# Two edge-key lists sorted one after the other, with the first list's rows gathered beside the second's sort, and one-hot blocks from 32 scalar comparisons

## The chip, the cores and the metric

The kernel runs on one core of a Trainium2 chip. The metric is the device time of one execution, in microseconds; the median of three runs stands for the kernel before. Engines are called TensorE (PE in the profile), VectorE (DVE), ScalarE (ACT), GpSimd (POOL) and SyncE (SP).

## What is computed

Cut to what matters:

```python
h = sum(xw * softmax(xw @ W, over the 4 frames))          # x (128,256,64) -> (128,64,64): 8192 nodes x 64
n = layernorm(h)                                          # per node, no weights
scores = (n Wa^T)(n Wb^T)^T * (1 - eye)                   # per sequence of 64 nodes
h = h + (scores @ (n Wu^T + b) / 64) @ Wr^T + n
z = layernorm(h)
# graph attention over M = 8192 nodes: 262144 given edges (src, dst) and one self loop per node
g = z @ W_gat                                             # 4 heads x 4 experts
e = leaky_relu(a_src[src] + a_dst[dst]); alpha = softmax of e over the edges of each dst
agg[dst] += g[src] * alpha                                # + b_gat, layernorm, mean over heads -> 4 scores a node
out = z-mixture: sum over the top 2 of 4 experts, softmax-weighted, of gelu(z W1 + b1) W2 + b2
return h + out
```

The edge indices are drawn between 0 and 16383, while there are 8192 nodes: an edge whose dst is 8192 or more is dropped, and a src of 8191 or more reads node 8191 ("far"). About a quarter of the edges are near and valid (65,720) and a quarter far and valid (65,523).

## The kernel before

**Layout.** 8192 nodes are 64 tiles (TILES) of 128 (P). `xn` and `h` hold 64 tiles of 64 features, `ext` what a node contributes (16 values of g, 4 source logits, 4 destination logits); its first 20 columns go to HBM as `table`, from which edges gather rows of 20.

**The sort.** An edge becomes one 32-bit key, NODE | FAR | dst << 13 | src, read as f32. The 262144 keys stand in `sort[0]` and `sort[1]`, [128, 2048] each, and are sorted bitonically from one into the other by VectorE. `compare` issues a minimum (L1158) and a maximum (L1159). The first 55 stages lie within rows and are issued as four compares of 128x512. Then a level for whole rows, and seven levels (k = 12 to 18) across partitions: ScalarE copies a half with the lane's sign (`turned`), TensorE transposes it (L979), VectorE compares from PSUM, and after the columns' stages a second transposition (L987) brings it back; 668 compares in all. The sequence on each engine is written by hand: `beside(k, part)` says which slots of other work TensorE and ScalarE do behind a level's transposes up (part 0) and down (part 1).

**Beside the sort.** Pooling runs in 16 steps beside the stages in rows: TensorE transposes and multiplies, VectorE takes the maximum and subtracts it (`shift_logits`, L1192 and L1194), ScalarE does the exponential, GpSimd the five sums and products (L527 to L532). GpSimd also checks the inverse (L553), centres and rescales both norms (L543, L549), masks attention's scores (L563) and adds its result (L566, L570). Attention, node and expert slots (`expert_slot`: L947, L955, L958, then a gelu on ScalarE) stand behind transposes; there are 32 experts' slots of 1024 nodes and one that ends the last: 14 beside levels 16 to 18, 19 behind the sort (`LAST_SLOTS`).

**Behind the sort.** The sorted keys go to HBM (`flat`). Counting heads of 128 keys (L1306), then one gather of `cut_words` (L581) gives where each tile's keys begin; `main_at` loads each tile's first 1024 keys (k_main, L593; eight columns of 128 per tile), and what is left over goes to an extra phase (`x_keys` L586, `x_rows` L614: 64 gathers) that runs once here. `window` passes (L601, and 65 counting instructions, L1409) count the far edges of each node.

**The main phase.** 16 batches of 4 tiles, 32 columns of 128 edges each. GpSimd issues 32 gathers a batch (L626) into one of three buffers (`RING`), waiting for `row_free` from the fourth on, and for all experts before batch 1, since two of the buffers are `hidden`, which the experts use. `make_hot` builds the batch's one-hot block in `turned_x` with one instruction of 128x4096 (L1471) from `lanes_row`, a row of lane numbers in PSUM, and each edge's node; `turn_hot` has TensorE transpose it (L1044) and ScalarE copy it. `batch` (L1484 to L1565) is the chain of scans, reductions and products that ends in an add to `state`. `merge` (L1591 to L1640) turns `state` into scores and gates, and sums the experts into `h`; parts of 16, 16, 16, 12 and 4 tiles (`PARTS`) are merged behind batches 3, 7, 11, 14 and 15. The extra phase, four sub-batches of 16 columns, runs ahead of the main batches.

```python
for b in range(N_MAIN):                                   # GpSimd, L618 on
    if b == 1:
        pool.wait_ge(S["expert_ready"], NE * NG)
    if b >= RING:
        pool.wait_ge(S["row_free"], b - RING + 1)
```

## Time and profile before

| | us |
|---|---|
| median of 3 runs | 1558.72 |
| lowest, highest | 1545.98, 1561.3 |
| the profiled execution: device time | 1558.18 |
| the profiled execution: span of the profile | 1556.4 |

The profile is of one execution. A row of the timeline is one instruction, or several alike in a run: its start from the span's start, its duration, engine, line, operation, what it writes and reads, and in brackets how long the engine had been idle ahead of it and what released it. A row of the groups gives busy time and mean duration of one, then the idle time just ahead of these instructions. An instruction's duration can overlap the next one's, so that the distance between two starts is what one costs in a row.

### The profile page before, as it was taken

Reading aid. Unit: us, or ns where it says so; the run is one execution under the profiler, and the core shown is the slowest. Engines: PE = TensorE matmul, PEld = TensorE weight load, DVE = VectorE, ACT = ScalarE, POOL = GpSimd, SP = SyncE. Lnnn points to the kernel's source line nnn. Section 1 sums busy time; section 2 is a strip of 40 time slices with the busy share of each in tenths; the row PEclk is TensorE's granted clock in tenths of the full one; section 3 lists DMA queues with packets and bytes.
Section 4 is the critical chain, followed back from the end, with each engine's and each line's share of the span. In section 5 each row is a group of like instructions: output and inputs, shape, how many; then the busy total and the mean of one; then the engine's idle time right before and its main releaser. Section 6 shows DMA issues by size and latency. Waiting matters only on the chain.

```text
span 1556.4 us, 13087 instructions
## 1 busy us (share of the span) xinstructions
PE 652.7 (42%) x4346; PEld 496.0 (32%) x4346; DVE 1075.5 (69%) x1909; ACT 350.5 (23%) x576; POOL 856.8 (55%) x763
## 2 busy tenths in 40 slices
PE   2444420138874077769999522331311221111221
PEld 2444310026654065446666322221211111111111
DVE  8999997996669988967395266667533733373365
ACT  1111112113322133222222222223211311131131
POOL 2666664453555100000677775577777777777771
PEclk9666665556655566665555555555555555555555
DMA  3111100000000003000111100011100100010000
GB/s 111 41 40 40 49 34 0 0 0 1 1 1 0 0 1 18 1 0 29 21 9 9 9 9 7 7 9 21 9 8 8 22 9 8 9 22 8 9 8 15
DMA packets 47777, 23.48 MB, mean 15 GB/s; under 512 B 28821, under 2 KB 46487, under 8 KB 47332
## 3 DMA queue, kind: packets, MB, share of 16 engines
q0 software_dynamic: 18848, 6.69, 4.8%
q1 hardware_dynamic: 28868, 16.02, 4.1%
q8 instruction: 33, 0.54, 0.1%
q14 instruction: 28, 0.23, 0.0%
HBM read 17.54 MB, written 5.11 MB: 15 GB/s over the span
## 4 chain that ended last, share of the span: by engine, by line
POOL 37%; PE 21%; DVE 21%; issue 18%; ACT 3%; POOLq 0%; DMA 0%; DVEq 0%; ACTq 0%
POOL hidden L626 16%; POOL xn L626 10%; DVE sort L1159 7%; DVE sort L1158 7%; PE pt L958 6%; PE pt L947 6%; POOL arena L528 3%; POOL arena L527 2%; POOL arena L530 2%; POOL arena L563 1%; PE pt L987 1%; POOL xn L553 1%; PE pt L979 1%; POOL h L532 1%; PE pt L912 1%
## 5 line engine op out<-in xcount | busy, mean ns | idle before, releaser
L626 POOL DMA_INDIRECT hidden<-table,src_main x320 | 316.3, 989 | 97.5 <-issue 97.5
L1158 DVE TENSOR_TENSOR sort<-sort 128x512 f32<-128x512 f32 (+1 forms) x306 | 285.1, 932 | 3.6 <-ACT sort L635 1.2
L1159 DVE TENSOR_TENSOR sort<-sort 128x512 f32<-128x512 f32 (+1 forms) x306 | 271.8, 888 | 0.0
L626 POOL DMA_INDIRECT xn<-table,src_main x192 | 190.8, 994 | 79.2 <-issue 58.2
L635 ACT ACTIVATE arena<-pt 128x512 f32<-128x512 f32 (+3 forms) x128 | 74.0, 591 | 196.2 <-PE pt L958 86.7
L1484 DVE TENSOR_TENSOR_SCAN top<-fence,pt 128x128 f32<-128x128 f32 (+1 forms) x20 | 8.4, 418 | 156.8 <-ACT is_end L635 156.8
L947 PE MATMUL pt<-turned_x,w_s 64*128 64x512 f32 x128 | 108.5, 993 | 1.2 <-ACT hidden L723 1.2
L958 PE MATMUL pt<-w_s,hidden 128*128 128x64 f32 x512 | 107.5, 397 | 0.0
L1051 PE MATMUL pt<-ident,packed 128*128 128x128 f32 (+1 forms) x20 | 8.3, 414 | 233.6 <-ACT packed L635 233.6
L958 PEld LDWEIGHTS pt<-w_s,hidden 128*128 128x128 f32 x512 | 101.8, 304 | 12.6 <-issue 12.6
L870 PE MATMUL pt<-tok_w,arena 128*128 128x128 f32 x256 | 59.8, 428 | 109.5 <-ACT arena L635 109.5
L581 POOL DMA_INDIRECT cut_words<-flat,cut_row_i x1 | 1.1, 1133 | 182.3 <-DVE cut_row_i L1314 182.3
L635 ACT ACTIVATE turned_x<-pt 128x1024 bf16<-128x1024 bf16 (+1 forms) x80 | 77.3, 1022 | 94.1 <-PE pt L1044 86.3
L870 PEld LDWEIGHTS pt<-tok_w,arena 128*128 128x128 f32 x256 | 55.7, 330 | 113.8 <-issue 113.8
L1072 PE MATMUL pt<-xn,turned_x 128*128 128x60 bf16 x576 | 32.0, 234 | 127.0 <-DVE xn L1547 127.0
L1051 PEld LDWEIGHTS pt<-ident,packed 128*128 128x128 f32 (+1 forms) x20 | 3.3, 165 | 237.0 <-issue 237.0
L527 POOL TENSOR_TENSOR arena<-arena 128x512 f32<-128x512 f32 x16 | 28.1, 1758 | 91.2 <-ACT arena L654 91.2
L1044 PE MATMUL pt<-ident_b,turned_x 128*128 128x128 bf16 x576 | 60.5, 283 | 26.6 <-DVE turned_x L1471 16.9
L614 POOL DMA_INDIRECT x_rows<-table,x_src x64 | 60.6, 946 | 19.5 <-issue 19.5
L1471 DVE TENSOR_TENSOR turned_x<-pt,sort 128x4096 bf16<-128x4096 f32 x16 | 70.7, 4422 | 0.4
L1072 PEld LDWEIGHTS pt<-xn,turned_x 128*128 128x128 bf16 x576 | 29.5, 127 | 128.4 <-issue 128.4
L1158 DVE TENSOR_TENSOR sort<-pt,sort 128x512 f32<-128x512 f32 x28 | 19.2, 687 | 71.8 <-ACT sort L635 71.8
(327 smaller groups left out, 1576.2 us busy)
## 6 DMA issues: line engine op xcount, KB each, us to landing
arena<-in_x SPq DMA_DIRECT2D x16, 512.0 KB, 3.5
hidden<-table,src_main POOLq DMA_INDIRECT x320, 2.4
xn<-table,src_main POOLq DMA_INDIRECT x192, 2.4
sort<-in_L_ffn_edge_index SPq DMA_DIRECT2D x2, 1024.0 KB, 5.7
out<-h SPq DMA_DIRECT2D x3, 512.0 KB, 3.3
flat<-zeros SPq DMA_DIRECT2D x1, 1280.0 KB
flat<-sort SPq DMA_DIRECT2D x1, 1024.0 KB, 3.8
x_rows<-table,x_src POOLq DMA_INDIRECT x64, 2.4
```

The costliest lines, as they stand in the source:

```text
L527: ch.mark(g.tensor_tensor(tr[:, :, 0:2], lg[:, :, 0:2], lg[:, :, 2:4], ALU.add))
L614: g.indirect_dma_start(x_rows[:, t, :], None, table, bass.IndirectOffsetOnAxis(ap=x_src[:, t:t + 1], axis=0))\
L626: g.indirect_dma_start(rows[b % RING][:, c, :], None, table, bass.IndirectOffsetOnAxis(ap=src_main[:, at:at + 1], axis=0))\
L635: return a.activation(dst, src, ACT.Copy, **kw)
L870: ins = t.matmul(pt[2 * s + 1][:, j * P:(j + 1) * P], frames_t[s][:, j, :], tok_w2[:], start=True, stop=True)
L947: ins = t.matmul(pt[2][:, i * 512:(i + 1) * 512], w1_s[:, e, :], xn2_t[:, first:first + 512], start=True, stop=True)
L958: ins = t.matmul(pt[3][:, i * F:(i + 1) * F], hidden[(j - 1) % 2][:, i * P:(i + 1) * P], w2_s[:, e, :], start=False, stop=(i == GE - 1))
L1044: ins = t.transpose(pt[0][:, j % 2 * 512 + c * P // 2:j % 2 * 512 + (c + 1) * P // 2] .bitcast(BF16), hot[b % 2][:, j * 8 + c, :], ident_b[:])
L1072: ins = t.matmul(sums_at(ph, b, c // ph.per_tile), hot[b % 2][:, c, :], wgt_b[:, c, :], start=(k == 0), stop=(k == ph.per_tile - 1))
L1158: v.tensor_tensor(lesser, lo, hi, ALU.min).then_inc(S["sorted_ops"], 1)
L1159: v.tensor_tensor(greater, lo, hi, ALU.max).then_inc(S["sorted_ops"], 1)
L1471: v.tensor_tensor(hot[b % 2][:, 0:ph.cols], lanes_row.unsqueeze(1).broadcast_to([P, ph.cols, P]), node.unsqueeze(2).broadcast_to([P, ph.co ...
```

## The change

* After 21 of the stages in rows (runs of 64 keys, 84 compares), one minimum and one maximum of 128x1024 split each pair of runs: the lower keys form the list NEAR, the upper ones the list REST, whose keys get the bit LISTED. Far is only marked where dst is valid, so that the near keys, the far ones and the dropped ones sort in this order. Each list has 1024 columns and is sorted by itself (`class List`, `sort_in_rows`, `sort_whole_rows`, `sort_level`): 120 compares in rows, 38 in the whole-row level, 378 in seven levels, 536 a list, of which 520 are of 128x256 and 16 of 128x512.
* Once NEAR is in HBM, its cut words, main keys and sources are worked out (`near` steps), and GpSimd loads rows of batches 0 to 5 (`REST_AFTER`) into seven buffers (`ROWS_OF`: both sort buffers' NEAR halves, `rows2`, two parts of `x_rows`, both `hidden`). Batch 5, the first in `hidden`, waits for all experts.
* Pooling, attention, norms and node work stand beside the 21 stages and NEAR's sort, by `TICKS` and slots. The mask and add of attention and the centring move from GpSimd to VectorE, in quarters, the rescaling to ScalarE (128 copies of 128x64), and the table is written by ScalarE's queue in quarters.
* The experts' 33 slots: 12 ahead of REST's first transposes, then one behind each transposition up and two behind each down; none behind the sort.
* The extra phase runs behind main batch 11 (`EXTRA_AFTER` = 12), and takes, trip by trip, what is left in NEAR, in REST or at REST's far end (`pick_trip`). Its gathers follow batch 11's. The merges of parts 0 to 3 stand ahead of batches 12 to 15, part 4 behind 15.
* `make_hot` issues one comparison of `iota` (bf16, 128x128, in SBUF) against a column of the nodes for each of the batch's 32 columns (16 in the extra phase).

```diff
+    ROWS_OF = (0, 1, 2, 3, 4, 5, 6, 0, 1, 2, 5, 6, 0, 1, 2, 5)
+    EXTRA_AFTER = 12
+    REST_AFTER = 6
-    RING = 3
...
+        EXPERT_ROWS = 12
+        def experts_at(k, part):
+            first = EXPERT_ROWS + 3 * (k - LOG_W - 1) + part
+            return range(first, first + 1 + part)
-        EXPERT = {16: (none, range(0, 2)), 17: (range(2, 5), range(5, 8)), 18: (range(8, 11), range(11, 14))}
-        LAST_SLOTS = range(14, NE * NG + 1)
...
+        def parts_before(b):
+            return range(b - EXTRA_AFTER, b - EXTRA_AFTER + 1) if b < N_MAIN else range(N_MAIN - EXTRA_AFTER, len(PARTS))
...
+            def load_rows(b):
+                buf = ROWS_OF[b]
+                if buf in ROWS_OF[0:b]:
+                    last = max(i for i in range(b) if ROWS_OF[i] == buf)
+                    pool.wait_ge(S["row_free"], last + 1)
+                if b == 5:
+                    pool.wait_ge(S["expert_ready"], NE * NG)
+                for c in range(MC):
+                    at = b * MC + c
+                    g.indirect_dma_start(rows[buf][:, c, :], None, table,
+                                         bass.IndirectOffsetOnAxis(ap=src_main[:, at:at + 1], axis=0))\
+                     .then_inc(S[f"row_in{buf}"], 16)
...
+            for b in range(REST_AFTER):
+                load_rows(b)
+
+            pool.wait_ge(S["list_out"], 32)
+            cut_words_of(2)
...
+            for b in range(REST_AFTER, EXTRA_AFTER):
+                load_rows(b)
+            pool.wait_ge(S["row_free"], 5)
...
             def make_hot(ph, b):
 
                 node = x_node[:, ph.columns(b)] if ph is EXTRA else \
                     node_of.rearrange("p t c -> p (t c)")[:, ph.columns(b)]
-                v.tensor_tensor(hot[b % 2][:, 0:ph.cols], lanes_row.unsqueeze(1).broadcast_to([P, ph.cols, P]),
-                                node.unsqueeze(2).broadcast_to([P, ph.cols, P]), ALU.is_equal)\
-                 .then_inc(ph.sem("hot_ready"), 1)
+                for c in range(ph.cols):
+                    ins = v.tensor_scalar(hot[b % 2][:, c], iota[:], node[:, c:c + 1], None, ALU.is_equal)
+                ins.then_inc(ph.sem("hot_ready"), 1)
...
             make_hot(MAIN, 0)
-            part = 0
-            for b in range(N_MAIN):
+            for b in range(EXTRA_AFTER):
+                batch(c1, MAIN, b, b, b == EXTRA_AFTER - 1)
+            dve.wait_ge(S["trips_ready"], 1)
...
+            make_hot(MAIN, EXTRA_AFTER)
+            dve.wait_ge(S["weights_in"], 16 * N_WEIGHTS)
+            for b in range(EXTRA_AFTER, N_MAIN):
+                for part in parts_before(b):
+                    merge(part, slice(PARTS[part][0], sum(PARTS[part])), PARTS[part][1])
                 batch(c1, MAIN, b, b, b == N_MAIN - 1)
```

**GpSimd's queue around the gathers.** Before, behind the windows, it holds the extra rows (`x_rows`) and then the batches' rows into `xn` and `hidden`:

```order
L611 ISA [waits x_src_ready]
L614 DMA x_rows<-table,x_src 128x20 x64
L626 DMA xn<-table,src_main 128x20 [waits src_ready]
L626 DMA xn<-table,src_main 128x20 x31
L626 DMA hidden<-table,src_main 128x20 [waits expert_ready]
L626 DMA hidden<-table,src_main 128x20 x63
L626 DMA xn<-table,src_main 128x20 [waits row_free]
L626 DMA xn<-table,src_main 128x20 x31
```

Now the rows of batches 0 to 5 (into `sort`, `rows`, `x_rows`, `hidden`) stand behind the first two gathers of cut words and the main keys, and the third gather of cut words, which needs the second list, behind batch 5:

```order
L655 DMA xn<-flat,main_at 128x128 [waits ext_x_ready,main_at_ready]
L634 DMA cut_words<-flat,cut_row_i 65x128 [waits cut_rows_ready]
L647 DMA sort<-table,src_main 128x20 [waits src_ready,table_out]
L647 DMA sort<-table,src_main 128x20 x63
L647 DMA rows<-table,src_main 128x20 x32
L647 DMA x_rows<-table,src_main 128x20 x64
L647 DMA hidden<-table,src_main 128x20 [waits expert_ready]
L647 DMA hidden<-table,src_main 128x20 x31
L634 DMA cut_words<-flat,cut_row_i 65x128 [waits cut_rows_ready,list_out]
L671 DMA xn<-flat,win_i 128x128 [waits win_idx]
L677 DMA x_keys<-flat,extra_at 64x128 [waits extra_at_ready]
```

The rows of batches 0 to 5 now stand ahead of the second list's words, windows (L671) and extra keys (L677).

**TensorE around a level of the sort.** Before, in the last level, 16 transposes down (L987) with three experts' slots behind them:

```order
L987 MATMUL pt<-ident,sort 128x128 [waits sorted_ops]
L987 MATMUL pt<-ident,sort 128x128 x7
L987 MATMUL pt<-ident,sort 128x128 [waits sorted_ops]
L987 MATMUL pt<-ident,sort 128x128 x7
L947 MATMUL pt<-turned_x,w_s 128x512 [waits hidden_ready]
L947 MATMUL pt<-turned_x,w_s 128x512
L955 MATMUL pt<-b_rows,ones_row 128x512 [waits expert_ready]
L958 MATMUL pt<-w_s,hidden 128x64 x8
L947 MATMUL pt<-turned_x,w_s 128x512 [waits hidden_ready]
L947 MATMUL pt<-turned_x,w_s 128x512
L955 MATMUL pt<-b_rows,ones_row 128x512 [waits expert_ready]
L958 MATMUL pt<-w_s,hidden 128x64 x8
```

Now, in a level of the second list, 8 transposes up (L1041) with one slot, then 8 down (L1050) with two:

```order
L1041 MATMUL pt<-ident,sort 128x128 [waits turned]
L1041 MATMUL pt<-ident,sort 128x128 x3
L1064 MATMUL pt<-turned_x,w_s 128x512 [waits hidden_ready]
L1064 MATMUL pt<-turned_x,w_s 128x512
L1072 MATMUL pt<-b_rows,ones_row 128x512 [waits expert_ready]
L1075 MATMUL pt<-w_s,hidden 128x64 x8
L1050 MATMUL pt<-ident,sort 128x128 [waits sorted_ops]
L1050 MATMUL pt<-ident,sort 128x128 x3
L1050 MATMUL pt<-ident,sort 128x128 [waits sorted_ops]
L1050 MATMUL pt<-ident,sort 128x128 x3
L1064 MATMUL pt<-turned_x,w_s 128x512 [waits hidden_ready]
L1064 MATMUL pt<-turned_x,w_s 128x512
```

A level has half the transposes, and its three slots are divided one and two. A slot is issued as before; all seven levels have such slots, and no slot is left behind the last.

**VectorE at the start of the main batches.** Before, two blocks, one instruction each, stand ahead of the first scan:

```order
L1377 CAST extra_at<-extra_f 64x1 [waits x_chain]
L1570 REGISTER_ALU
L1570 COMPARE_AND_BRANCH
L1471 TENSOR_TENSOR turned_x<-pt,sort 128x4096 x2
L1484 SCALAR_TENSOR_TENSOR top<-fence,pt 128x128 [waits fence_done,logits_turned]
L1486 TENSOR_TENSOR top<-top,is_end 128x128 [waits v_chain]
L1491 CAST tops<-pt 128x32x4 [waits top_turned]
```

Now the same two blocks are 64 comparisons:

```order
L1735 TENSOR_TENSOR state<-state,xn 128x64x16 [waits v_chain]
L1736 TENSOR_TENSOR state<-sort 128x64x4
L1747 TENSOR_SCALAR turned_x<-iota,xn 128x128 [waits expert_ready,v_chain]
L1747 TENSOR_SCALAR turned_x<-iota,xn 128x128 x63
L1759 SCALAR_TENSOR_TENSOR top<-fence,pt 128x128 [waits fence_done,logits_turned]
L1761 TENSOR_TENSOR top<-top,is_end 128x128 [waits v_chain]
L1766 CAST tops<-pt 128x32x4 [waits top_turned]
```

## Rows read from the trace of the kernel before

**Rows 1.** The page, part 1: busy time and instructions of each engine.

```profile
PE 652.7 (42%) x4346; PEld 496.0 (32%) x4346; DVE 1075.5 (69%) x1909; ACT 350.5 (23%) x576; POOL 856.8 (55%) x763
```

**Rows 2.** Windows: us, busy of PE, PEld, DVE, ACT, POOL, clock, DMA share, GB/s.

```profile
800.00:880.00 80.00, 75.98 (x212) 47.25 (x211) 37.68 (x94) 18.51 (x22) 60.57 (x64) 0.50 0.10 9
1300.00:1500.00 200.00, 36.13 (x634) 30.57 (x635) 86.83 (x217) 36.69 (x75) 152.83 (x155) 0.53 0.11 11
```

**Rows 3.** The page, part 5: gathers of the main batches on GpSimd.

```profile
L626 POOL DMA_INDIRECT hidden<-table,src_main x320 | 316.3, 989 | 97.5 <-issue 97.5
...
L626 POOL DMA_INDIRECT xn<-table,src_main x192 | 190.8, 994 | 79.2 <-issue 58.2
```

**Rows 4.** Timeline, VectorE: make_hot, a scan, a merge's start, the next make_hot.

```profile
1034.34 4.42 DVE L1471 TENSOR_TENSOR turned_x<-pt,sort 128x4096 bf16<-128x4096 f32 x1
...
1040.14 0.42 DVE L1484 TENSOR_TENSOR_SCAN top<-fence,pt 128x128 f32<-128x128 f32 x1 [1.38 <-ACT is_end L635]
...
1057.62 0.20 DVE L1591 TENSOR_SCALAR sort<-sort 128x64 f32<-128x64 f32 x1
...
1078.90 4.42 DVE L1471 TENSOR_TENSOR turned_x<-pt,sort 128x4096 bf16<-128x4096 f32 x1
```

**Rows 5.** Timeline, VectorE: 512 columns late in the sort; 256 columns behind it.

```profile
710.53 0.68 DVE L1158 TENSOR_TENSOR sort<-sort 128x512 f32<-128x512 f32 x1
711.14 0.68 DVE L1159 TENSOR_TENSOR sort<-sort 128x512 f32<-128x512 f32 x1
...
880.24 0.42 DVE L1455 TENSOR_TENSOR xn<-sort,clamped 128x256 f32<-128x256 f32 x1
880.57 0.42 DVE L1454 TENSOR_TENSOR sort<-ext,sort 128x256 f32<-128x256 f32 x1
```

**Rows 6.** Timeline, VectorE: first compare, and compares beside pooling.

```profile
22.00 1.06 DVE L1158 TENSOR_TENSOR sort<-sort 128x512 f32<-128x512 f32 x1 [0.24 <-DVE heads_under L1149]
...
34.62 1.22 DVE L1194 TENSOR_TENSOR arena<-pt,arena 128x1024 f32<-128x1024 f32 x1
...
39.24 2.84 DVE L1158 TENSOR_TENSOR sort<-sort 128x512 f32<-128x512 f32 x1
...
47.18 1.23 DVE L1194 TENSOR_TENSOR arena<-pt,arena 128x1024 f32<-128x1024 f32 x1
```

**Rows 7.** The page, part 5: minimum from transposed columns, with its idle time.

```profile
L1158 DVE TENSOR_TENSOR sort<-pt,sort 128x512 f32<-128x512 f32 x28 | 19.2, 687 | 71.8 <-ACT sort L635 71.8
```

**Rows 8.** Timeline, TensorE: experts' slots at two clocks, and transposes.

```profile
646.69 3.78 PE L947 MATMUL pt<-turned_x,w_s 64*128 64x512 f32 x4
...
654.54 3.78 PE L947 MATMUL pt<-turned_x,w_s 64*128 64x512 f32 x4
...
672.03 3.68 PE L979 MATMUL pt<-ident,sort 128*128 128x128 f32 x16 [1.72 <-ACT sort L635]
...
679.79 1.98 PE L947 MATMUL pt<-turned_x,w_s 64*128 64x512 f32 x4
...
683.94 1.98 PE L947 MATMUL pt<-turned_x,w_s 64*128 64x512 f32 x4
```

**Rows 9.** Groups of VectorE: the counting of a window pass.

```profile
L1409 DVE TENSOR_SCALAR_CACHE_REDUCE xn<-win_node 128x768 bf16<-128x768 bf16 x65 | 56.8, 947 | 0.0
```

**Rows 10.** Timeline, VectorE: make_hot of two extra sub-batches.

```profile
906.86 2.29 DVE L1471 TENSOR_TENSOR turned_x<-pt,x_node 128x2048 bf16<-128x2048 f32 x1
...
923.61 2.29 DVE L1471 TENSOR_TENSOR turned_x<-pt,x_node 128x2048 bf16<-128x2048 f32 x1
```

**Rows 11.** Timeline, VectorE: the last scan.

```profile
1525.53 0.42 DVE L1484 TENSOR_TENSOR_SCAN top<-fence,pt 128x128 f32<-128x128 f32 x1 [6.62 <-ACT is_end L635]
```

**Rows 12.** Timeline, VectorE: a comparison of lanes against one scalar per partition.

```profile
19.54 0.28 DVE L1137 TENSOR_SCALAR sel<-iota,cut_row 65x128 f32<-65x128 bf16 x1
```

**Rows 13.** Timeline, GpSimd: two gathers that took longer than 0.94.

```profile
771.40 1.04 POOL L614 DMA_INDIRECT x_rows<-table,x_src  x1 [0.30 <-issue]
...
1072.92 1.97 POOL L626 DMA_INDIRECT hidden<-table,src_main  x1 [0.30 <-issue]
```

More of the change, by code:

```diff
@@ L349, in audio_tower @@
         AHEAD_ROWS, AHEAD_UP, AHEAD_DOWN = 1, 1, 1
[L351 to L356 removed]
+        NEAR = List(0, FULL_OPS)
+        REST = List(1, NEAR.end()[0])
         def pairs(ap, s):
             return ap.rearrange("p (a t s) -> p a t s", t=2, s=s)
[L365 to L367 removed]
@@ L368, in audio_tower @@
[L368 to L375 removed]
+        LAG = 8
@@ new lines, in check_inverse, with add_norm @@
+            def check_inverse(q):
+                pool.wait_ge(S["inverse"], 2 * q + 2)
+                g.tensor_tensor(xn[:, quarter(q)], xn[:, quarter(q)], inverse, ALU.mult).then_inc(S["checked"], 1)
+            def add_norm(q):
+                pool.wait_ge(S["n1_done"], q + 1)
+                g.tensor_tensor(h[:, quarter(q)], h[:, quarter(q)], xn[:, quarter(q)], ALU.add)\
+                 .then_inc(S["summed"], 1)
+            for slot in range(ROW_SLOTS + 5):
+                if slot < ROW_SLOTS:
+                    pool_step(slot)
+                q = norm_quarter(slot, 4)
+                if q is not None:
+                    check_inverse(q)
+                q = norm_quarter(slot, 8)
+                if q is not None:
+                    add_norm(q)
@@ new lines, in slot_work, with turned @@
+            def slot_work(slot):
+                attention_slot(slot - LAG)
+                if slot < ROW_SLOTS:
+                    exp_slot(slot)
+                norm_slot(slot)
+                for m in node_groups(slot):
+                    nodes_slot(m)
+            def turned(one, k):
+                cur = one.level_start(k)[1]
+                for i in range(2):
+                    act.wait_ge(S["sorted_ops"], one.ended_rows(k, i))
+                    copy(one.half(1 - cur, i), one.half(cur, i), scale=turn[:, k - LOG_W:k - LOG_W + 1])\
+                        .then_inc(S["turned"], 1)
@@ L1169, in one_half, with ahead @@
                         b[:, :, 0], b[:, :, 1])
-            def ahead(n, lead, step):
+            def ahead(n, lead, step, beside=None):
                 for m in range(n + lead):
@@ L1177, in ahead, with across_halves @@
                         step(1, m - lead)
-            def across_halves(cur):
+                    if m == n // 2 and beside is not None:
+                        beside()
+            def across_halves(one, cur):
                 dve.wait_ge(S["sorted_ops"], max(ended))
-                compare((0, 1), half(cur, 0), half(cur, 1), half(1 - cur, 0), half(1 - cur, 1))
-                return 1 - cur
+                compare((0, 1), one.half(cur, 0), one.half(cur, 1), one.half(1 - cur, 0), one.half(1 - cur, 1))
@@ new lines, in runs, with sort_in_rows @@
+            def runs(whole, dst, k, j):
+                a, b = (buf.rearrange("p (u r a t s) -> p u r a t s", r=2, a=2 ** (k - j - 1), t=2, s=2 ** j)
+                        for buf in (whole, dst))
+                for r in range(2):
+                    if ops:
+                        dve.wait_ge(S["sorted_ops"], ops - 2 if j < k - 1 or r == 1 else ops)
+                    compare((0, 1), a[:, :, r, :, 0], a[:, :, r, :, 1], b[:, :, r, :, r], b[:, :, r, :, 1 - r])
+            def sort_in_rows(one, after):
+                cur, stages = 0, 0
+                for k in range(6, LOG_W):
+                    for j in range(k - 1, -1, -1):
+                        runs(one.whole(cur), one.whole(1 - cur), k, j)
+                        cur = 1 - cur
+                        stages += 1
+                        after(stages)
+                assert (ops, cur) == one.level_start(LOG_W)
@@ L1308, in _ @@
-            dve.wait_ge(S["v_chain"], c1.n)
-            dve.sem_inc(S["heads_split"], 1)
-            dve.wait_ge(S["heads_counted"], 1)
+                    if stages in TICKS:
+                        dense(TICKS.index(stages))
+            assert stages == FULL_STAGES and cur == 1
+            dve.wait_ge(S["sorted_ops"], ops)
+            both = pairs(sort[1][:], RUN)
+            v.tensor_tensor(NEAR.whole(0).rearrange("p (a s) -> p a s", s=RUN), both[:, :, 0], both[:, :, 1], ALU.min)\
+             .then_inc(S["sorted_ops"], 1)
```

1208 lines of the change are left out of this document (676 added, 532 removed).

## The prediction

> **What bounds the kernel now.** I read the page's first part, then the windows, then the timelines of three stages. No engine is full over the span: VectorE is busy 69%, GpSimd 55%, TensorE 42% [rows 1]. The windows tell stages apart [rows 2]. Behind the sort (800 to 880 us) TensorE works 76 of 80 us on experts at a granted clock of 0.50, the level of 1.2 GHz, while VectorE has 38. In the main batches (1300 to 1500) GpSimd is busy 153 of 200 and VectorE 87. GpSimd's 153 is not all: each gather of edge rows is followed by an issue gap, so 512 gathers cost (316.3 + 97.5 + 190.8 + 58.2)/512 = 1.295 us each, and 32 of a batch 41.4 [rows 3]. VectorE needs less: a batch's chain runs 17.5 us from scan to last add, make_hot 4.42, then 1.38 idle, 23.3 in all; with a merge of 16 tiles (21.3) behind it, 43.2 [rows 4]. So the main batches go at the pace of the gathers or just under it (four batches: 165.6 of gathers, 113 of VectorE with the merge), and before them VectorE's sort, 668 compares of two rows' halves, sets the time. A whole-row compare of 512 columns starts 0.60 us after the one before, one of 256 columns 0.34 [rows 5]. The sort runs till about 716 us; beside pooling it is held: a step there has period 47.18 - 34.62 = 12.56, of which 8 x 0.60 + 2.39 (shift_logits) is its own and 5.35 is GpSimd, as the 2.84 us compare shows [rows 6].
>
> The change attacks this by letting gathers run beside the second half of the sort. It pays by order: more compares, experts nowhere behind the sort, and all extra work behind batch 11. So I add up the path anew, in four boundaries.
>
> **S1, the first list sorted: 506.** First compare at 22.0 [rows 6] plus one added 128x2048 pass, 2.3: 24.3. 84 compares of 512 columns and two of 1024: 84 x 0.60 + 2.3 + 21 hand-overs of 0.12 = 55.4. First list: 520 x 0.34 + 16 x 0.60 + hand-overs 5.6 = 192 [rows 5]. The 16 shift_logits move with it, 38.3. Both norms' passes over 4096 columns, now with centring on VectorE, 8 x 4.6 and small steps: 44. Attention's mask and add, moved from GpSimd: 16 x (0.60 + 0.35) = 15.2. Held by GpSimd: 16 x 5.35 = 85.6 for the pool steps, and 17.2 for the two passes it keeps, 8192 columns at the same 2.1 ns a column: 103. Waits: before, the 14 hand-overs to transposed columns left VectorE idle 71.8 us, 5.1 each, mostly behind slots on TensorE and ScalarE [rows 7]. Now each moves half as many blocks, and the slots beside the first list are small; I take 1.0 each, 20 for the slots that overrun, 8 for the row level and the first tick, less 8 that overlap: 34. Sum 24.3 + 55.4 + 192 + 38.3 + 44 + 15.2 + 103 + 34 = 506. Bounds: 14 less if the hand-overs cost nothing, 37 more if each stays 5.1 (57 less the 20 counted for slots). The rescaling that moves to ScalarE (128 copies of 128x64) and the table written from ScalarE's queue I put at nothing: ScalarE is busy 23% [rows 1], and the compares of the first list hide them; uncovered, 128 such copies would be some 20.
>
> **S2, the second list sorted: S1 + 311 = 817.** Nothing but experts stands beside it. A slot takes 654.54 - 646.69 = 7.85 us at the low clock and 683.94 - 679.79 = 4.15 at the high one, which came only behind 16 transposes that filled 3.68 us [rows 8]. Twelve slots stand ahead of the first transposes: 12 x 7.85 = 94, with the counting in front 100, more than the 120 compares of 0.34 there (41); then the row level, 16. Each level then has 8 transposes (1.84 us) twice and three slots: 3 x 7.85 + 3.68 = 27.2 on TensorE. VectorE needs 42 compares (15 us) for the lowest level and 66 (23 us) for the highest, and waits for transposes and ScalarE's copies between. So three levels at 27.2, then 27.9, 29.2, 30.5 where both alternate, and 25.6 for the last: 195. The cover of the gathers is this stage: 160 gathers x 1.295 = 207 begin some 22 behind S1 and fit.
>
> **T, the first one-hot block: S2 + 132 = 949.** Here is the hidden cost. Batch 5's 32 gathers wait for all experts, and stand on GpSimd's queue ahead of the second list's cut words, its windows and its extra keys. The last two slots end about 3 behind S2: 3 + 41.4, cut words 3.6, small steps 8; then the window pass: 65 counts of 947 ns overlap to 0.83 each, 54, with loads 60 [rows 9]; sides, decoding and own edges 16. Sum 132.
>
> **X, extra rows landed: T + 317 = 1266.** Batch 0's buffer comes free 24 behind T. Batches 7 to 11 each wait for a buffer and take 42 with it: 210. Then 64 gathers of 1.25 for the extra rows, 80.5, and 2.4 to land. VectorE's batches (12 x 25) hide behind this.
>
> **The end: X + 263 = 1530.** Four extra sub-batches of 16.75 [rows 10], 66 with the shorter first, and 5.7 for starting and decoding the next; batches 12 to 15 with their four large merges ahead of them: make_hot 6.3, three times 21.3 + 6.3 + 17.5 = 135, then 19.1 + 17.4; from there 13.7 to the end, since before the last scan stands at 1525.53 of 1556.4 [rows 11]. Their gathers (4 x 42 behind X) are ahead of use. The chain starts where the merges used to be spread through batches whose pace GpSimd set: this is what is given back.
>
> **The new make_hot** is 32 comparisons of 128 columns against a pointer, in place of one of 4.42. The nearest row is such a comparison on 65 partitions, 0.28 us, of which the last 0.08 overlap the next: 0.20 x 32 = 6.3 [rows 12]. Between half of a 256-column interval, 0.17 (5.4), and no overlap at all (9.0) I take 6.3, since that row has the same operands. Five stand on the path: -5 to +13.
>
> By the Trainium skill (VectorE: DVE Perf Modes) bf16 operands in SBUF can go four columns a cycle; my 5.4 would be the number by it.
>
> Sum: span 1530, and 1.8 around it (1558.2 against 1556.4 for the profiled execution): **1532 us**, 1.7% under the median of 1558.7, whose runs spread from 1546 to 1561. Its profiled run stands at the median.
>
> **Rivals.**
> 1. *The hand-overs keep their price.* The 71.8 us [rows 7] speak for it: the new kernel puts attention and node slots at the same places, with half the compares to cover them. Then S1 is 37 later: 1569. Against it: those waits came from expert slots of 7.85 in threes, and the first list has none. Chance 0.15.
> 2. *Slower: gathers held by the sort.* Each gather beside the second list stands against compares with two operands in SBUF. One gather of batch rows beside merge work took 1.97 and not 0.94 [rows 13]. 160 gathers have 311 - 22 us: from 1.81 each on they end behind S2. At 1.97 + 0.30 = 2.27, they take 363, and the second list's cut words and all behind them come 74 later: 1606. Against it: TensorE paces this list, VectorE is idle a third of it. Chance 0.09.
> 3. *One-hot comparisons hold gathers.* Beside the 12 main batches gathers are the path; if each 6.3 us block stops GpSimd in nine of them, 57 are added: 1589. Against it: the one gather that met a small conversion took 1.04 in place of 0.94 [rows 13]. Chance 0.06.
> The Trainium skill states the mechanism (SBUF — State Buffer, section "SBUF: two separate sides"): while VectorE runs in a fast mode that uses the shared port pair, GpSimd can't write descriptors for its DMAs. By this rule the new form, alone in having such a mode, speaks against the change; the old one with an operand in PSUM leaves GpSimd free.
> 4. *TensorE gets the high clock beside the second list.* Then slots cost 4.15: 12 x 3.7 = 44 fewer before the row level, and levels fall to VectorE's own pace, 36 fewer: 1452. For it: 16 transposes did raise the clock [rows 8]. Against it: now 8 stand there, half as long. Chance 0.15.
> 5. *The lists aren't what the change says.* The inputs have 65,720 near keys, at most 1105 in a tile, all in the first list by the split: one extra trip as before. A second trip would cost 66 + 83. Held for excluded.
>
> **How the numbers follow.** The forecast has 0.55, with an own range of 1500 to 1560 (make_hot -5 to +13, hand-overs -14 to +15, boundaries' small steps 10 either way). The range from 1450 to 1590 takes in rivals 1, 3 and most of 4 and leaves out 2. About 1% (1543 to 1574) is what a measurement of this kernel can tell from no change. Faster by over 1%: 0.15 from rival 4 and three quarters of the forecast, 0.56. Within: the rest of the forecast and most of rival 1, 0.24. Slower: 0.20.
>
> **What the profile after would show.** Last compare of the first list near 506, of the second near 817; first make_hot near 949; 32 comparisons in 6.3; gathers of batch 5 behind the last expert, not beside the sort, and GpSimd free of work between batch 4's rows and then; the extra sub-batches near 1266. The forecast is wrong if TensorE's clock stands at 1.0 in the second list, if gathers beside it exceed 1.8 us, if VectorE's idle time ahead of the transposed compares of the first list is over 30 us, or if batches 6 to 11 need more than 42 us each.

## The result and the profile after

The changed kernel takes 1510.35 us (median of 4 runs, 1501.37 to 1514.38) against 1554.26 for the kernel before (4 runs of the same comparison): a ratio of 0.971, 95% interval 0.964 to 0.978. A second comparison on one chip gave 0.9705 (0.966 to 0.975). The forecast was 1532, 1.7% under the 1558.7 of the runs shown then, and 1.4% under the 1554.3 of this comparison. The sign was right and the size too small: 44 us were gained where 22 to 27 were forecast. The profiled span is 1510.4 where the sum said 1530, so the question is where a sum of 1530 us was 20 too long.

The windows between the forecast's boundaries show it. Columns as in [rows 2]:

```profile
24.00:485.70 461.70, 261.18 (x1153) 216.12 (x1153) 430.04 (x747) 154.54 (x320) 146.30 (x88) 0.59 0.08 23
485.70:603.60 117.90, 96.21 (x266) 59.00 (x265) 63.05 (x184) 24.23 (x30) 80.31 (x78) 0.50 0.11 15
603.60:809.10 205.50, 184.42 (x534) 116.58 (x535) 136.65 (x379) 53.12 (x82) 89.35 (x89) 0.50 0.06 5
809.10:938.30 129.20, 6.28 (x30) 4.71 (x30) 84.04 (x240) 2.51 (x3) 67.96 (x72) 0.50 0.09 13
938.30:1252.60 314.30, 96.39 (x1590) 81.77 (x1590) 193.06 (x800) 82.45 (x148) 221.78 (x226) 0.57 0.09 8
1252.60:1510.40 257.80, 49.86 (x777) 41.05 (x777) 186.19 (x686) 72.00 (x168) 126.97 (x128) 0.52 0.11 14
```

The boundaries are single rows. Timeline of VectorE, where the heads of each sorted list are read (the first row right behind the first list's last compare, the second behind the second's):

```profile
485.77 0.17 DVE L1497 TENSOR_SCALAR head_i<-sort 128x8 int32<-128x8 int32 x1
...
809.13 0.17 DVE L1497 TENSOR_SCALAR head_i<-sort 128x8 int32<-128x8 int32 x1
```

The summary of one line's instructions (duration shortest/median/longest in ns, then the first and last start) gives the other two, the first one-hot comparison at 938.3 and the last gather of extra rows at 1249.3, landed some 2.4 behind its end:

```profile
L1747 DVE TENSOR_SCALAR turned_x<-iota,xn x512: 236/249/493, 938.3 to 1442.7; 128x128 bf16<-128x128 bf16 x171
```
```profile
L693 POOL DMA_INDIRECT x_rows<-table,x_src x64: 940/944/1328, 1168.3 to 1249.3; - x64
```

| stretch | forecast | measured | difference |
|---|---|---|---|
| to the first list sorted | 506 | 485.7 | -20.3 |
| second list | 311 | 323.4 | +12.4 |
| to the first one-hot block | 132 | 129.2 | -2.8 |
| to the extra rows landed | 317 | 314.3 | -2.7 |
| to the end | 263 | 257.8 | -5.2 |

Three of five stretches came within 2.2% of their own length. The first list was 4% shorter than forecast and the second 4% longer. A small difference of large sums is as uncertain as the sums: 1.3% of the span was half of the gain.

The page's groups that answer to [rows 3] and [rows 7], and the waits of 93.7 and 38.3 us that the forecast had called the hidden cost:

```profile
L647 POOL DMA_INDIRECT sort<-table,src_main x192 | 187.7, 978 | 119.8 <-issue 57.9
L647 POOL DMA_INDIRECT hidden<-table,src_main x160 | 156.2, 976 | 142.2 <-ACT arena L705 93.7
...
L1279 DVE TENSOR_TENSOR sort<-pt,sort 128x256 f32<-128x256 f32 x56 | 23.6, 421 | 79.7 <-ACT sort L705 79.6
```
```profile
POOL hidden L647 <- ACT arena L705: 93.7, 1, 93.7
...
DVE cut_less L1522 <- DMA cut_words<-flat,cut_row_i: 38.3, 1, 38.3
```

The first comes from the waits from 600 to 870 us, on GpSimd; the second from those from 809 to 870, on VectorE. GpSimd has loaded the rows of batches 0 to 4 by 720, stands still until the last expert is in (batch 5's first gather starts at 813.5), loads batch 5, and only then fetches the second list's cut words, for which VectorE waits.

A gather took 976 to 1013 ns by the page's groups, as before. The granted clock was 0.50 all through the second list: TensorE stayed at 1.2 GHz.

### The profile page after: what moved, and what is told of

Its sections match the earlier page's. It is cut to its first block, busy times and chain, and to the rows that moved or that the text cites. A ratio compares the mean times of both kernels' runs of the same rounds, so it can differ in the third digit from the quotient of the medians.

```text
span 1510.4 us, 14118 instructions
## 1 busy us (share of the span) xinstructions
PE 695.9 (46%) x4354; PEld 520.2 (34%) x4354; DVE 1109.6 (73%) x3073; ACT 390.8 (26%) x756; POOL 738.8 (49%) x709
## 4 chain that ended last, share of the span: by engine, by line
DVE 39%; PE 25%; POOL 17%; issue 13%; ACT 5%; DMA 2%; POOLq 0%; DVEq 0%; SPq 0%; ACTq 0%
DVE sort L1280 10%; DVE sort L1279 9%; PE pt L1075 6%; PE pt L1064 6%; POOL hidden L647 6%; POOL sort L647 4%; POOL x_rows L693 4%; POOL rows L647 2%; DVE turned_x L1747 2%; DVE arena L1386 1%; DVE arena L1385 1%; PE pt L1041 1%; PE pt L1050 1%; ACT xn L705 1%; ACT turned_x L705 1%
## 5 line engine op out<-in xcount | busy, mean ns | idle before, releaser
L1279 DVE TENSOR_TENSOR sort<-sort 128x256 f32<-128x256 f32 (+1 forms) x522 | 274.5, 526 | 56.9 <-ACT sort L705 52.4
L1280 DVE TENSOR_TENSOR sort<-sort 128x256 f32<-128x256 f32 (+1 forms) x522 | 272.0, 521 | 0.0
L647 POOL DMA_INDIRECT sort<-table,src_main x192 | 187.7, 978 | 119.8 <-issue 57.9
L647 POOL DMA_INDIRECT hidden<-table,src_main x160 | 156.2, 976 | 142.2 <-ACT arena L705 93.7
L1064 PE MATMUL pt<-turned_x,w_s 64*128 64x512 f32 x128 | 120.9, 1097 | 0.0
L647 POOL DMA_INDIRECT rows<-table,src_main x96 | 97.0, 1010 | 29.3 <-issue 29.3
L705 ACT ACTIVATE arena<-pt 64x512 f32<-64x512 f32 (+3 forms) x96 | 57.0, 623 | 140.2 <-PE pt L1075 98.1
L1747 DVE TENSOR_SCALAR turned_x<-iota,xn 128x128 bf16<-128x128 bf16 x512 | 88.3, 282 | 0.6 <-issue 0.2
L1279 DVE TENSOR_TENSOR sort<-pt,sort 128x256 f32<-128x256 f32 x56 | 23.6, 421 | 79.7 <-ACT sort L705 79.6
L647 POOL DMA_INDIRECT x_rows<-table,src_main x64 | 64.8, 1013 | 19.5 <-issue 19.5
L1161 PEld LDWEIGHTS pt<-ident_b,turned_x 128*128 128x128 bf16 x576 | 52.8, 133 | 44.4 <-issue 43.2
```

Source lines behind the costliest of these rows:

```text
L647: g.indirect_dma_start(rows[buf][:, c, :], None, table, bass.IndirectOffsetOnAxis(ap=src_main[:, at:at + 1], axis=0))\
L705: return a.activation(dst, src, ACT.Copy, **kw)
L1064: ins = t.matmul(pt[2][:, i * 512:(i + 1) * 512], w1_s[:, e, :], xn2_t[:, first:first + 512], start=True, stop=True)
L1161: ins = t.transpose(pt[0][:, j % 2 * 512 + c * P // 2:j % 2 * 512 + (c + 1) * P // 2] .bitcast(BF16), hot[b % 2][:, j * 8 + c, :], ident_b[:])
L1279: v.tensor_tensor(lesser, lo, hi, ALU.min).then_inc(S["sorted_ops"], 1)
L1280: v.tensor_tensor(greater, lo, hi, ALU.max).then_inc(S["sorted_ops"], 1)
```

## The experiments

All ran against the kernel before on the same chip; e1 is the changed kernel once more, as base.

**e1, the changed kernel again.**

> The changed kernel without an edit, beside the kernel before on the same chip, as the base of the other runs. Measured so far 0.971 of before (0.964 to 0.978), where the forecast was 0.983. If the boundaries of its profile (first list sorted 495, second 809, first one-hot block 938, extra rows landed 1253, end 1510) come out within 3 us again, the 20 us by which the forecast of the span was too long are real and lie ahead of 495 (10.6) and behind 1253 (5 to 8). If the ratio comes out near 0.983, the miss was the spread of the runs.

Measured: 1508.79 (6 runs), 0.9705 of before. First list 486.5, second 810.6, first scan 952.1 (950.4 in the first profile), end 1511.5. The boundaries repeat within 2 us, so the 20 us are the sum's error and not noise. The expectations of e1 and e5 put the end of the first list at 495 in the first profile. The row shows 485.8: 20 us of the miss lie ahead of it, and 12 come back in the second list.

**e2, the old make_hot in the changed kernel; e3, the new one in the kernel before.**

```diff
-                for c in range(ph.cols):
-                    ins = v.tensor_scalar(hot[b % 2][:, c], iota[:], node[:, c:c + 1], None, ALU.is_equal)
-                ins.then_inc(ph.sem("hot_ready"), 1)
+                v.tensor_tensor(hot[b % 2][:, 0:ph.cols], lanes_row.unsqueeze(1).broadcast_to([P, ph.cols, P]),
+                                node.unsqueeze(2).broadcast_to([P, ph.cols, P]), ALU.is_equal)\
+                 .then_inc(ph.sem("hot_ready"), 1)
```

(e2, which also copies the lanes to PSUM first, once; e3 is the reverse edit in the other kernel.)

> The changed kernel with the old make_hot, one instruction of 128x4096 with the lanes in PSUM. Theory: a block costs 5.34 in its new form (32 x 0.167) against 4.42, and 7 or 8 blocks stand on the path, so this is 5 to 7 us faster than the changed kernel (near 1504). Rival (the Trainium skill's rule that VectorE's fast modes keep GpSimd from writing descriptors): beside the nine or more blocks that gathers run along, each block holds them up to 5 us, and this is 30 to 50 us faster (near 1470), with gathers beside the blocks shorter than now.

> The kernel before with only the new make_hot. Theory: its batches between merges go at the pace of the gathers, 41 us, so a block that is 0.9 longer costs where VectorE sets the pace, in the extra phase and around the merges: 3 to 8 us slower. Rival: the new form holds gathers, in 16 batches that are paced by them: 40 to 80 us slower, and gathers beside the blocks longer than 0.94.

Measured: e2 1506.48, 0.9686 (0.964 to 0.973), 2.3 under e1, which the intervals tell neither from nothing nor from the 5 to 7 expected, but far from the 30 to 50 of the rival. e3 1.0002 (0.997 to 1.003): no difference of more than about 5 us either way; the 3 to 8 expected can't be confirmed, the 40 to 80 are excluded. The blocks themselves are plain. VectorE in the changed kernel and the same place in e2, both with gathers beside the block:

```profile
1349.36 5.39 DVE L1747 TENSOR_SCALAR turned_x<-iota,xn 128x128 bf16<-128x128 bf16 x32
1354.67 0.41 DVE L1759 TENSOR_TENSOR_SCAN top<-fence,pt 128x128 f32<-128x128 f32 x1
```
```profile
1347.90 4.42 DVE L1748 TENSOR_TENSOR turned_x<-pt,xn 128x4096 bf16<-128x4096 f32 x1
1352.23 0.41 DVE L1761 TENSOR_TENSOR_SCAN top<-fence,pt 128x128 f32<-128x128 f32 x1
```

Start to start a block costs 5.31 now and 4.33 in the old form. The last block of the changed kernel has no gather beside it, and costs 5.20:

```profile
1437.66 5.28 DVE L1747 TENSOR_SCALAR turned_x<-iota,xn 128x128 bf16<-128x128 bf16 x32
1442.86 0.41 DVE L1759 TENSOR_TENSOR_SCAN top<-fence,pt 128x128 f32<-128x128 f32 x1
```

Do gathers suffer beside it? GpSimd's timeline at a block that runs from 967.85 to 973.51, then at batch 1's chain, with what VectorE did there:

```profile
967.54 0.94 POOL L647 DMA_INDIRECT sort<-table,src_main  x1 [0.30 <-issue]
968.78 0.95 POOL L647 DMA_INDIRECT sort<-table,src_main  x1 [0.30 <-issue]
970.04 0.94 POOL L647 DMA_INDIRECT sort<-table,src_main  x1 [0.30 <-issue]
...
986.34 1.32 POOL L647 DMA_INDIRECT sort<-table,src_main  x1 [0.30 <-issue]
987.97 1.32 POOL L647 DMA_INDIRECT sort<-table,src_main  x1 [0.30 <-issue]
```
```profile
986.02 0.83 DVE L1819 TENSOR_TENSOR xn<-xn 128x640 f32<-128x640 f32 x1 [0.80 <-ACT xn L705]
987.65 0.82 DVE L1822 TENSOR_TENSOR xn<-xn 128x640 bf16<-128x640 f32 x1 [0.80 <-ACT xn L705]
```

Gathers beside the 32 comparisons take their 0.94; these two, which meet an operation of 0.82 us with two operands in SBUF, take 1.32. From 950 to 1260 us, none of the 55 gathers beside comparisons took over 0.99, while 23 of the 31 beside these two operations took 1.14 to 1.33. So a single long instruction with two such operands delays a gather, by 0.38 here, and the row of short ones does not. By the Trainium skill (SBUF — State Buffer, section "SBUF: two separate sides") a fast mode of VectorE, or a second SBUF operand against a GpSimd operation that reads SBUF, takes the port pair for one instruction at a time. The 1.32 beside the two operations agrees. That each comparison is over in 0.17 us may be why nothing shows; no run here tells whether they take the pair at all.

**e4, batch 5 behind the second list's words.**

```diff
-    REST_AFTER = 6
+    REST_AFTER = 5
```

> The changed kernel with REST_AFTER = 5: batch 5's 32 gathers, which wait for all experts, stand behind the second list's cut words, windows and extra keys. Theory: the 41 us of these gathers stood on the path between the second list and the first one-hot block, VectorE idle 38 of them; all that follows moves ahead by 38 to 41: near 1470, first one-hot block near 898. Rival: what comes next on GpSimd's queue (batch 5, 6, 7) is late instead, since VectorE's windows slow the gathers or batch 7 waits for them, and less than 20 are gained.

Measured: 1466.15, 0.9466 (0.942 to 0.951), 42.6 under e1. The first scan comes at 905.8 where it was at 950.4. Of these 44.6, 8 lie ahead of the edit: in this profile the first list was sorted at 477.7. So 37 belong to the edit and the rest to a better clock. The six runs show the two: 1465.4 to 1466.2 at a mean clock of 0.563, and 1477.4 and 1477.7 at 0.553 and 0.555. Against the runs of e1 at 0.553 and 0.554 (1512.7 and 1513.2) the latter are 35 faster. The windows to the first list's end, of the changed kernel, then of e4:

```profile
24.00:485.70 461.70, 261.18 (x1153) 216.12 (x1153) 430.04 (x747) 154.54 (x320) 146.30 (x88) 0.59 0.08 23
```
```profile
24.00:477.70 453.70, 247.16 (x1153) 204.48 (x1153) 429.85 (x748) 154.85 (x320) 146.20 (x88) 0.62 0.08 24
```

VectorE is busy for the same 430 us; with TensorE's granted clock at 0.62 in place of 0.59 it idles 24 and not 32. That is how the clock enters the time of this kernel. The hidden cost is shown: a queue's order, one constant, was worth 37 us.

**e5, no rows beside the second list.** `REST_AFTER = 0`, and a wait between the second and third gather of cut words.

> The changed kernel with REST_AFTER = 0: no batch's rows are gathered beside the second list's sort (one wait for the first two gathers of cut words is added). Theory: the sort is paced by TensorE, so its boundaries stay within 3 us of 495 and 809; GpSimd is free of batch 5's wait there, so the first one-hot block comes near 898; then batches 0 to 11 go at 41 us a batch from about 862 on, extra rows follow near 862 + 497 + 83 = 1442, and 258 more: near 1700, some 190 slower than the changed kernel. That is the worth of the gathers beside the sort. Rival: the gathers hold the second list's compares, and the second list ends more than 10 us earlier without them.

Measured: 1657.76, 1.069 (1.063 to 1.075) of before: slower than before by 107 us, and 149 over e1. The second list, here without a gather beside it:

```profile
488.20:811.80 323.60, 280.64 (x799) 175.63 (x800) 199.68 (x562) 77.29 (x111) 9.42 (x6) 0.50 0.01 4
```

323.6 us with VectorE busy 199.7; with 160 gathers beside it 323.4 and 199.7 (63.05 + 136.65). The gathers don't lengthen the list, and in the changed kernel they took 1.00 on average there and 1.46 at most, where 0.94 is their undisturbed time and the second rival needed 1.8: it falls. My 190 for the loss was too high because I let the gathers begin at 862, where they began behind the windows and extra keys at 830, 32 earlier. Without its overlap the change is a loss; with it a gain.

**e6, small pooling steps; e11, small passes by quarters.** What is left out is in the expectations; e6's edit on two of the operations:

```diff
-                ch.mark(g.tensor_tensor(tr[:, :, 0:2], lg[:, :, 0:2], lg[:, :, 2:4], ALU.add))
-                ch.link(g.tensor_tensor(fr, fr, lg, ALU.mult))
+                ch.mark(g.tensor_tensor(tr[:, :, 0:2, 0:1], lg[:, :, 0:2, 0:1], lg[:, :, 2:4, 0:1], ALU.add))
+                ch.link(g.tensor_tensor(fr[:, :, :, 0:1], fr[:, :, :, 0:1], lg[:, :, :, 0:1], ALU.mult))
```

> The changed kernel with three of the five operations of a pooling step on GpSimd cut to one column in 64 (weighted sums are left out, so the output isn't the reference's), the two of 256 columns left. It measures the term 'held by GpSimd' of the forecast, 5.35 us a step. The forecast's own figure: 2048 of 2560 columns gone at 2.1 ns, 4.3 us a step, first list sorted 68 us earlier, near 427. What the trace of the changed kernel suggests (compares beside steps are in all 80 to 91 us longer than their undisturbed length, less than the 103 of the forecast): 50 to 60 us earlier, near 440. If it is less than 40, VectorE waits for something else there.

> The changed kernel with GpSimd's two passes by quarters (check of the inverse and sum of norm and input) on one column in 64 (most of both is left out, so the output isn't the reference's). It measures the 17.2 us that the forecast put on them, 8192 columns at 2.1 ns. If that price holds, the first list is sorted 15 to 17 earlier, near 470. What the run with small pooling steps left of the held time (20 us for these passes and two operations of 256 columns a step, 16384 columns) suggests 5 to 9 instead: near 479. The granted clock decides 8 us there by itself, so the held time of the compares is read as well: 90 now, by the forecast's price 73, by the other 81 to 85.

One run each, 1466.96 (e6) and 1504.04 (e11). The windows to the first list's end, e6 and e11:

```profile
24.00:440.60 416.60, 255.23 (x1153) 211.36 (x1153) 361.90 (x747) 154.58 (x320) 74.47 (x88) 0.62 0.09 26
```
```profile
24.00:477.40 453.40, 262.32 (x1152) 216.81 (x1152) 419.25 (x748) 154.48 (x320) 129.37 (x88) 0.60 0.08 24
```

VectorE's busy time, 430.0 in the changed kernel, holds what GpSimd takes from it, since a held instruction counts as busy. In e6 it falls by 68.1: 4.26 us a step for 2048 columns, where the forecast had 4.3. But the list is sorted only 45 earlier, because VectorE now idles 54.7 and not 31.7: with the pooling faster, it waits for TensorE's logits. Those waits in e6, then in the changed kernel:

```profile
DVE arena L1385 <- PE pt L963: 24.9, 10, 4.7
```
```profile
DVE arena L1385 <- PE pt L963: 5.7, 3, 3.1
```

My second guess, 50 to 60, read the held time from the compares alone and missed small operations that are held too (eight of 128x16 at L1409 took 0.92 us each, and 0.18 in e6). In e11 busy time falls by 10.8, where the forecast had put 17.2 on these passes; the list is sorted 8.3 earlier. So the price of a column carried over from pooling steps was right for pooling steps and 1.6 times too high for passes that stand alone.

**e7, narrow experts.**

```diff
-                        first = g * GE * P + i * 512
-                        ins = t.matmul(pt[2][:, i * 512:(i + 1) * 512], w1_s[:, e, :], xn2_t[:, first:first + 512],
+                        first, n = g * GE * P + i * 512, 512 if j == 0 else 64
+                        ins = t.matmul(pt[2][:, i * 512:i * 512 + n], w1_s[:, e, :], xn2_t[:, first:first + n],
```

> The changed kernel with the experts' first products 64 columns wide in place of 512, apart from the first slot (most of the experts' work is left out, so the output isn't the reference's). A slot falls from 7.85 to about 4.6 us at the same clock. Theory: TensorE paces the second list. Twelve slots ahead of its first transposes then cost 38 less, three low levels 9.8 less each and the higher ones less, until VectorE's own 20 to 24 us a level show: second list in 314 - 38 - 45 = about 230 us, first one-hot block some 83 earlier. But the 160 gathers beside it need 207 and 16 ahead of them, so batch 5 follows right behind. Rival: the gathers or VectorE pace the list, and it ends within 20 us of 809.

Measured in one run: 1447.34; second list from 485.6 to 746.7, 261.1 us and not 323.4, first scan 64 earlier.

```profile
485.60:746.70 261.10, 201.35 (x812) 170.96 (x812) 199.77 (x562) 77.28 (x111) 175.20 (x166) 0.50 0.09 11
```

TensorE paces the second list, as the forecast had it; the rival, less than 20, falls. But it fell by 62 and not 83: TensorE then idles 60 us and VectorE 61 of the 261, as each waits for the other at every hand-over, and my 230 had left these waits out.

**e8, the extra phase behind batch 9.**

```diff
-    EXTRA_AFTER = 12
+    EXTRA_AFTER = 10
...
-            return range(b - EXTRA_AFTER, b - EXTRA_AFTER + 1) if b < N_MAIN else range(N_MAIN - EXTRA_AFTER, len(PARTS))
+            return {10: (0,), 11: (1,), 13: (2,), 15: (3,), 16: (4,)}.get(b, ())
```

> The changed kernel with the extra phase behind batch 9 in place of 11, and merges ahead of batches 10, 11, 13, 15 and at the end. Theory: from the first one-hot block on GpSimd paces batches 7 to 11 (VectorE idle 18 of 42 us each), and behind the extra rows VectorE paces everything while GpSimd runs dry. Two batches moved behind the extra phase let their gathers run beside extra phase and merges: extra rows land 83 us earlier, and VectorE's chain behind them is two batches longer, 46 to 50: 25 to 37 us faster, near 1480. Rival: merges among batches hold gathers (up to 2 us each) and the gain is under 15.

Measured: 1487.54, 0.9573 (0.950 to 0.965), 21.3 under e1, between the theory's 25 to 37 and the rival's 15. The first gather of extra rows is issued at 1086.3 and not 1168.3. The first scan of the extra phase, in the changed kernel and in e8:

```profile
1253.33 0.41 DVE L1759 TENSOR_TENSOR_SCAN top<-fence,pt 64x128 f32<-64x128 f32 x1 [23.71 <-ACT is_end L705]
```
```profile
1185.23 0.41 DVE L1759 TENSOR_TENSOR_SCAN top<-fence,pt 64x128 f32<-64x128 f32 x1 [2.03 <-ACT is_end L705]
```

In the changed kernel VectorE waited 23.7 us for this scan, and ScalarE ahead of it 21.6 for the rows; in e8 the rows land 82 earlier, but VectorE is then still in batch 9's chain and waits only 2.0, so the scan comes only 68 earlier. Two more batches behind it cost 46 (23.1 and 23.2 from scan to scan), as forecast, and 68 less 46 leaves the 21. The forecast had let the whole 82 count. Merges do hold some gathers, up to 2.0 us, but no scan behind the extra phase waits for rows, so they are not what is missing.

**e9, the three together; e10 and e12, experts behind the sort.** e9 has the edits of e2, e4 and e8. e10 and e12 add to e9, with 4 and 8 for the constant, and the same loop on ScalarE:

```diff
-        EXPERT_ROWS = 12
+        EXPERT_ROWS = 4
...
+            for j in range(EXPERT_ROWS + 3 * LEVELS, EXPERTS):
+                expert_slot(j)
             pe.wait_ge(S["sides_ready"], 1)
```

> The edits of the runs that gained, together: REST_AFTER = 5, the extra phase behind batch 9, and the one-instruction make_hot. Theory: they lie in different stretches (second list to first one-hot block; the main batches; the length of a block), so their gains add: 1466 less 21 less 2 to 6, near 1440, and the ratio to before 0.925 to 0.935. Rival: with batch 5 moved, GpSimd's queue and VectorE pace each other differently in the main batches, and one of the gains is had only once: 1455 or more.

> The kernel of e9 with EXPERT_ROWS = 4: four experts' slots ahead of the second list's first transposes in place of 12, and eight behind the sort, ahead of the turned sides, where TensorE was idle for 120 us. Theory: TensorE paces the second list (7.85 a slot), so it ends 8 x 7.85 = 63 earlier, near 746; its 160 gathers end near 718 and don't hold it. The eight slots run beside the window counts and end some 10 ahead of their use; all behind moves by 55 to 63: near 1380. Rival: the gathers, or VectorE's own 41 us of compares ahead of the first transposes, pace what is left, and batch 5, which waits for all experts, comes late for its use: less than 30 gained.

> The kernel of e10 with EXPERT_ROWS = 8: four experts' slots behind the sort in place of eight. In e10 the second list ended 44 earlier than in e9, but TensorE stood idle beside it, the last expert ended at 836 and not 807, and batch 5, which waits for it, brought the extra rows no earlier (first gather at 1043 in both); in all 12 were gained, not 55. Theory: two chains end together. VectorE's: first scan + 533; GpSimd's: last expert + 288 of gathers + 302. With four slots the last expert ends near 818 (extra rows landed near 1108, end 1410) and the first scan comes near 887 (end 1420): 1415 to 1425 in all, 5 to 15 less than e10. Rival: the waits for the last expert don't matter and the first scan alone does: then this is slower than e10 by the 20 that the first scan comes later, near 1445.

| | second list sorted | last expert in | first scan | first extra gather | median | ratio (interval) |
|---|---|---|---|---|---|---|
| e9 | 804.2 | 808 | 907.8 | 1043.4 | 1442.58 | 0.929 (0.924 to 0.933) |
| e10 | 760.7 | 837 | 867.0 | 1043.4 | 1430.92 | 0.920 (0.916 to 0.924) |
| e12 | 778.7 | 824 | 884.9 | 1029.1 | 1421.03 | 0.915 (0.911 to 0.919) |

e9's gains add up (expected 1440). e10 fell to its rival: 12 gained and not 55. GpSimd's queue in e10 and e12 shows the wait that took over, ahead of batch 5's first gather:

```profile
837.28 0.94 POOL L647 DMA_INDIRECT hidden<-table,src_main  x1 [56.77 <-ACT arena L705]
```
```profile
824.04 0.94 POOL L647 DMA_INDIRECT hidden<-table,src_main  x1 [25.49 <-ACT arena L705]
```

The gathers behind it are one uninterrupted row, so a first scan 41 us earlier brought the extra rows no sooner, and VectorE waited 29.6 for them. From this, e12 was forecast by two chains at 1415 to 1425 and measured at 1421; its rival said 1445. e12 is 6% faster than the changed kernel by the ratios, 0.915 against 0.9705.

## Why the prediction was right or wrong

*The order of the stages* held: gathers of batches 0 to 4 beside the second list and fitting in it, batch 5 behind the last expert, GpSimd idle before it, the extra rows as the next bound, VectorE's chain at the end. e4 shows the wait for batch 5, e5 the worth of the gathers beside the second list, e7 TensorE's pace there. What failed are sizes of terms.

*The step that failed is the term of the first list*, 506 for 485.7. It has two halves. Work: the forecast's terms without its waits and hand-overs are 506 - 24.3 - 34 - 8 = 440, measured 430.0. Of these 10, 6 are the passes by quarters, priced by pooling steps (e11); the pooling steps themselves were priced right for four fifths of their columns (e6); 4 are spread. Idle time: 34 of waits and 8 of hand-overs, measured 31.7, or 24 in a run with the better clock (e4). The hand-overs to transposed columns, of which the forecast feared most, cost 12.7 where 14 was said, against the 71.8 of [rows 7]: the first rival is refuted. The groups of VectorE, first list alone:

```profile
L1279 DVE TENSOR_TENSOR sort<-pt,sort 128x256 f32<-128x256 f32 x28 | 11.8, 420 | 12.7 <-ACT sort L705 12.7
```

What is left of the idle time is 19 where the forecast had 28. The largest part of these 28, 20 for slots that overrun, was an estimate for which it had no row.

*The second list was 12 longer than forecast*, which hid part of the error. Ten of it lie in its seven levels, 205.5 for 195. A low level takes 28.5 and not 27.2, since TensorE stands idle ahead of each level's transposes; that is 4.5 over the four lower levels, and the other six lie in the upper three, where TensorE and VectorE alternate. TensorE, then ScalarE, where one level meets the next:

```profile
632.18 1.97 PE L1041 MATMUL pt<-ident,sort 128*128 128x128 f32 x8 [1.30 <-ACT sort L705]
...
660.70 1.97 PE L1041 MATMUL pt<-ident,sort 128*128 128x128 f32 x8 [1.29 <-ACT sort L705]
```
```profile
659.44 0.60 ACT L705 ACTIVATE arena<-pt 128x512 f32<-128x512 f32 x1 [3.02 <-PE pt L1075]
659.93 1.32 ACT L705 ACTIVATE sort<-sort,turn 128x512 f32<-128x512 f32 x2
```

ScalarE takes the last slot's copy first, then the two signed copies that the transposes need, although VectorE's compares had long been done. I had added TensorE's own work and not what ScalarE puts between two pieces of it.

*The new make_hot* cost 5.2 to 5.3 start to start in the last stretch, and not 6.3. Four such blocks stand there, so that this is 4 of the 5.2 us by which the end was too long. In batches 2 to 9 a block took 5.6 to 5.8. Gathers alone don't explain it, as the block of 5.31 had them beside it too. The row it was priced by [rows 12] compares from bf16 to f32; this one writes bf16. The lower bound, 5.4, was the right end.

By the Trainium skill (VectorE: DVE Perf Modes, section "Mode 4×_2P — both tricks at once") such operations on bf16 operands in SBUF go at four columns a cycle. The forecast's 5.4, named beside it, was half an interval of 256 columns in f32 and not worked out from that rate, so the 5.31 measured does not bear the rate out; no run here tells it from the fixed part of so short an instruction.

*The stretch of the hidden cost and the one behind it* came within 3 us each. The first gather behind a freed buffer was issued at 962.2, 24 behind the first block, as forecast.

*The other rivals.* Gathers held by the sort: refuted (e5; they took 1.00 on average, and the forecast's sign of being wrong was 1.8). One-hot comparisons holding gathers: refuted by e2, e3 and the rows. TensorE at the high clock beside the second list: it stayed at 0.50; but the clock does move the first list by 8 us from run to run, and with it the medians. The reference time moved as well, from 1558.7 to 1554.3.

*Open:* why the passes by quarters hold VectorE less per column than pooling steps, what sets the granted clock in the first list's levels, and what lengthens a one-hot block in batches 2 to 9.

## What to carry to other kernels

Read what is queued behind a waiting instruction, and try to move it: batch 5's wait for the experts was in the forecast as a cost of 41 us and could be taken away by one constant, for 37 us where the whole change had brought 44. When several edits move work off a path, write down both chains that end together (here last expert plus gathers, and first scan plus VectorE's batches); the one that is not being shortened tells how far it pays, as e10 and e12 showed. And where a gain is a small difference of large sums, price each term by a row with the same operands and neighbours, since an error of 1% in the sum was half of the answer.

## What the runs showed of the hardware

A held instruction counts as busy: with GpSimd's work cut by 72 us (146.3 to 74.5), VectorE's busy time fell by 68 with the same 747 instructions. Gathers issued on GpSimd did not lengthen the 560 operations of the second list at all (199.7 us either way), although GpSimd's own arithmetic holds VectorE for more than half of its duration (10.8 us less in e11, where GpSimd's own time fell by 16.9). And the reverse is small: a gather beside one two-operand instruction of 0.82 us took 1.32 in place of 0.94, beside 32 comparisons of 0.17 its usual 0.94, and these comparisons took 5.31 beside gathers and 5.20 without.
